# The first group's query and key rows taken from the split buffer itself, and the modulation's gate rows made between score tiles

## The chip, the core and the metric

The kernel runs on one core of one Trainium2 chip. Its five engines work side by side: TensorE (PE, matrix products into PSUM), VectorE (DVE), ScalarE (ACT), GpSimd (POOL) and SyncE (SP, which here only starts transfers). The metric is the device time of one execution in microseconds, of which the median of several runs is taken. The program is written out by hand, one instruction stream for each engine; the streams meet at semaphores.

## The reference

A transformer block with adaptive layer norm, for a batch of 4 sequences of 1024 tokens with 256 features, 16 heads of 16 features each:

```python
mod = (_silu(L0_c) @ L0_wmod).reshape(L0_c.shape[0], 6, 1, -1)
sa, ca, ga, sb, cb, gb = (mod[:, 0], mod[:, 1], mod[:, 2], mod[:, 3], mod[:, 4], mod[:, 5])
ga = (2 * (ga >= 0) - 1) * jnp.maximum(jnp.abs(ga), 0.25)
gb = (2 * (gb >= 0) - 1) * jnp.maximum(jnp.abs(gb), 0.25)
h = _layernorm(x, axis=-1) * (1 + ca) + sa
x = x + ga * _L0_attn_ref(h, ...)          # softmax attention; the first key's weight is halved
h = _layernorm(x, axis=-1) * (1 + cb) + sb
x = x + gb * _L0_ffn_ref(h, ...)           # a gated recurrence over the batch, then an output layer
```

Inside the attention, `scores = Q K^T / 4` for every head, `probs = softmax(scores)`, and `out = probs V`. The four factors `sa, ca, sb, cb` are used as columns (one value per feature on a partition), the two gates `ga, gb` as rows (the same 256 values on all partitions).

## The kernel before

**Work and stages.** The batch is worked through one sequence at a time. The heads form 8 groups of two. A score tile is 128 queries by 512 keys for one head; a step is four such tiles (two heads, two halves of the keys), and a group takes 8 steps. Each score is computed twice. First `max_scores` makes a tile with the queries on the partitions, and DVE reduces it to one maximum per query (`maximum`, line 820). Later `exponents` makes it with the keys on the partitions and the maxima included, and ACT takes the exponential. The maxima run `LEAD` = 13 steps ahead of the exponentials. So ahead of the first exponential 13 score steps stand alone: all 8 of group 0 and 5 of group 1. This text numbers them 0 to 12. Step 13 is the first that also has exponentials.

**The stack.** Queries and keys are made transposed, in tiles of 128 features by 512 tokens: `qk` tiles 0 and 1 are the queries of heads 0 to 7 for the first and second half of the tokens, 2 and 3 the keys, 4 to 7 the same for heads 8 to 15. ACT moves such a tile from PSUM into `whole`, which has two places. DVE (tiles 0 to 3) or POOL (4 to 7) splits it into a rounded part and a rest, in `parts`, which also has two places: tile k uses place k % 2, so split 2 overwrites what split 0 left. SP stores both parts to `halves` in memory. A score tile reads the `stack`: for each head of a group 48 rows, three blocks of 16, each a part of the query or of the key. A group's stack is loaded from `halves` by 12 transfers of 64 KB (`load_stack`). There are four slots; group g uses slot g % 4.

**The opening.** For the first sequence all this comes before any score tile, in the order of the list `PROLOGUE`: columns of the modulation (`modT` 0), transposed features (`hT`), `qk` 0 to 3, the values (`v`), more columns (`modT` 1), the gate rows (`mod_rows` 0 to 3, eight matmuls each in the trace), `qk` 4 to 7, `from_c0` (three tiles of one-column products) and the transpose of the first maxima (`maxT`). Of these 26 entries the first `BESIDE_SCORES` = 18 run one after the other; the rest stand one by one behind score steps, the last one (`maxT`) behind step 10. A tile goes to a PSUM bank by its place in the list; the entries behind score steps use the four banks that the exponentials take later, so the score tiles keep their three banks for themselves.

**Who waits for whom around the change.** The first score tile waits on `stack_in[0]` for 12 loads of group 0. Six of them (keys) are issued by SP in `load_stack(before, 5)`, six (queries) by ACT, both once all four stores of `qk` 0 to 3 have landed. ACT's gate-row copies (line 749) stand behind its six issues. A score tile's bank is free when DVE has reduced it, so with three banks the fourth tile of a step waits for the first maximum. The transposed maxima travel from `maxT` by an ACT copy and two SP transfers to the stack, and only then may the exponentials start.

## Time and profile before

| | |
|---|---|
| Median of 3 runs | 1095.49 us (1092.52 to 1096.87) |
| The profiled execution | 1099.42 us, its span 1097.6 us |
| PE busy | 1028.6 us, 94% of the span |
| DVE busy | 865.7 us, 79% |
| ACT busy | 658.1 us, 60% |
| POOL busy | 284.5 us, 26% |
| Chain that ended last, by engine | PE 79%, DVE 15%, issue 2%, DMA 2%, ACT 1% |

The span runs from the first to the last instruction; the rest of an execution's time lies around it. A busy share is a mean over the whole span, while the change touches the first 90 us, so the stretches there have to be read by themselves.
### The profile page before, as it was taken

Reading aid. Unit: us, or ns where it says so; the run is one execution under the profiler, and the core shown is the slowest. Engines: PE = TensorE matmul, PEld = TensorE weight load, DVE = VectorE, ACT = ScalarE, POOL = GpSimd, SP = SyncE. Lnnn points to the kernel's source line nnn. Section 1 sums busy time; section 2 is a strip of 40 time slices with the busy share of each in tenths; the row PEclk is TensorE's granted clock in tenths of the full one; section 3 lists DMA queues with packets and bytes.
Section 4 is the critical chain, followed back from the end, with each engine's and each line's share of the span. In section 5 each row is a group of like instructions: output and inputs, shape, how many; then the busy total and the mean of one; then the engine's idle time right before and its main releaser. Section 6 shows DMA issues by size and latency. Waiting matters only on the chain.

```text
span 1097.6 us, 16533 instructions
## 1 busy us (share of the span) xinstructions
PE 1028.6 (94%) x5840; PEld 511.8 (47%) x5840; DVE 865.7 (79%) x1658; ACT 658.1 (60%) x1231; POOL 284.5 (26%) x280
## 2 busy tenths in 40 slices
PE   5899999999999999999999999999999999999882
PEld 4653445433344454444344455555344345555771
DVE  6589978899989888888899887676879997612768
ACT  3106776777767767667657767555667776565231
POOL 4200235950233422000433412100430011103424
PEclk9958999999989999999899999999889999999996
DMA  6833123121412421112212412110212110004203
GB/s 250 173 100 71 30 84 121 40 61 36 112 30 69 126 88 44 40 62 78 55 31 88 141 53 57 30 60 21 74 29 69 31 31 2 20 21 190 89 20 134
DMA packets 58146, 78.56 MB, mean 72 GB/s; under 512 B 20816, under 2 KB 39120, under 8 KB 57040
## 3 DMA queue, kind: packets, MB, share of 16 engines
q1 hardware_dynamic: 57872, 77.11, 24.0%
q8 instruction: 47, 0.77, 0.3%
q10 hardware_dynamic: 192, 0.39, 0.3%
q14 instruction: 35, 0.29, 0.1%
HBM read 44.97 MB, written 27.26 MB: 66 GB/s over the span
## 4 chain that ended last, share of the span: by engine, by line
PE 79%; DVE 15%; issue 2%; DMA 2%; ACT 1%; DVEq 0%; ACTq 0%; SPq 0%; POOL 0%
PE acc L485 21%; PE scores L443 16%; PE scoresT L466 16%; DVE max_half L820 8%; PE scoresT L500 5%; PE scoresT L502 4%; PE scoresT L501 4%; PE scoresT L510 2%; PE scoresT L519 2%; PE scoresT L512 2%; PE scoresT L511 2%; PE scoresT L546 1%; PE scores L500 1%; PE scores L502 1%; PE scores L501 1%
## 5 line engine op out<-in xcount | busy, mean ns | idle before, releaser
L820 DVE TENSOR_REDUCE max_half<-scores 128x1 f32<-128x512 f32 x1024 | 644.1, 684 | 135.1 <-PE scores L443 134.2
L702 ACT ACTIVATE probs<-scoresT 128x512 f32<-128x512 f32 x1024 | 546.5, 601 | 206.9 <-PE scoresT L466 206.0
L443 PE MATMUL scores<-stack 48*128 48x512 f32 x1024 | 298.8, 446 | 22.9 <-DVE max_half L820 19.0
L485 PE MATMUL acc<-probs,v_now 128*32 128x512 f32 x2048 | 279.8, 619 | 0.0
L466 PE MATMUL scoresT<-stack 51*128 51x512 f32 x1024 | 264.2, 485 | 2.3 <-ACT probs L702 1.9
L466 PEld LDWEIGHTS scoresT<-stack 51*128 51x128 f32 x1024 | 106.8, 188 | 223.6 <-ACT probs L702 180.0
L443 PEld LDWEIGHTS scores<-stack 48*128 48x128 f32 x1024 | 143.4, 192 | 139.0 <-DVE max_half L820 120.5
L485 PEld LDWEIGHTS acc<-probs,v_now 128*32 128x32 f32 x2048 | 41.0, 109 | 80.7 <-issue 51.5
L1168 POOL TENSOR_SCALAR f_hi<-whole 128x512 fp32r<-128x512 f32 x36 | 22.3, 621 | 168.6 <-ACT whole L735 120.8
L500 PE MATMUL scoresT<-f_hi,w_hi 128*128 128x512 f32 x134 | 59.8, 446 | 4.2 <-DVE f_lo L890 4.2
L1265 POOL TENSOR_SCALAR cell<-cell_sum 128x1024 f32<-128x1024 f32 x6 | 6.3, 1048 | 197.6 <-DVE cell_sum L915 197.6
L502 PE MATMUL scoresT<-f_hi,w_lo 128*128 128x512 f32 x134 | 53.4, 398 | 0.0
L501 PE MATMUL scoresT<-f_lo,w_hi 128*128 128x512 f32 x134 | 53.2, 397 | 0.0
L763 ACT ACTIVATE gates<-scoresT,cols 128x512 f32<-128x512 f32 x24 | 16.6, 690 | 53.6 <-PE scoresT L502 53.6
L510 PE MATMUL scoresT<-w_hi,f_hi 128*128 128x256 f32 x160 | 48.1, 301 | 0.0
L1170 POOL TENSOR_TENSOR f_lo<-whole,f_hi 128x512 fp32r<-128x512 f32 x36 | 46.1, 1281 | 3.0
L1159 POOL TENSOR_SCALAR parts<-whole 128x512 fp32r<-128x512 f32 x28 | 17.4, 621 | 110.8 <-ACT whole L744 102.6
L511 PE MATMUL scoresT<-w_lo,f_hi 128*128 128x256 f32 x160 | 44.5, 278 | 0.0
L512 PE MATMUL scoresT<-w_hi,f_lo 128*128 128x256 f32 x160 | 44.4, 277 | 0.0
L1231 POOL TENSOR_TENSOR rstd<-var_eps,minus_half 128x4 f32<-128x4 f32 x16 | 16.4, 1022 | 99.0 <-DVE var_eps L859 98.5
L744 ACT ACTIVATE whole<-scoresT,cols 128x512 f32<-128x512 f32 x31 | 21.4, 690 | 33.8 <-PE scoresT L502 33.8
L500 PEld LDWEIGHTS scoresT<-f_hi,w_hi 128*128 128x128 f32 x134 | 25.5, 190 | 27.0 <-issue 18.9
(196 smaller groups left out, 1035.8 us busy)
## 6 DMA issues: line engine op xcount, KB each, us to landing
stack<-halves SPq DMA_DIRECT2D x378, 64.0 KB, 2.9
halves<-parts SPq DMA_DIRECT2D x32, 512.0 KB, 2.8
x<-in_x SPq DMA_DIRECT2D x4, 1024.0 KB, 7.7
xn<-in_x SPq DMA_DIRECT2D x3, 1024.0 KB, 5.8
x_spill<-x SPq DMA_DIRECT2D x3, 1024.0 KB, 4.6
pre_spill<-attn SPq DMA_DIRECT2D x12, 256.0 KB, 2.0
stack<-pre_spill SPq DMA_DIRECT2D x3, 1024.0 KB, 7.6
probs<-x_spill SPq DMA_DIRECT2D x12, 256.0 KB, 9.9
```

Source lines behind the costliest of these rows:

```text
L443: mm(scores[m % BANKS][:, :], q_of(slot, h)[0:STACK, kt * P:(kt + 1) * P], k_of(slot, h)[0:STACK, kh * HALF:(kh + 1) * HALF], start=True, ...
L466: mm(take_turn(ph, 4 * i + n)[:, :], k_of(slot, h)[0:ROWS, kt * P:(kt + 1) * P], q_of(slot, h)[0:ROWS, qh * HALF:(qh + 1) * HALF], start=T ...
L485: one = mm(acc[j:j + 32, :], v_now[:, kt, head * VW:head * VW + 32], probs[:, step % (LAG + 1), h, qh * HALF:(qh + 1) * HALF], start=(kt = ...
L500: mm(dst, w1, hi[:, dt, :], start=begin, stop=False)
L501: mm(dst, w1, lo[:, dt, :], start=False, stop=False)
L502: one = mm(dst, w2, hi[:, dt, :], start=False, stop=end)
L510: mm(by_token(dst)[:, c, :], f_hi[:, dt, t], w_hi[:, u, dt, :], start=(dt == 0), stop=False)
L511: mm(by_token(dst)[:, c, :], f_hi[:, dt, t], w_lo[:, u, dt, :], start=False, stop=False)
L512: one = mm(by_token(dst)[:, c, :], f_lo[:, dt, t], w_hi[:, u, dt, :], start=False, stop=(dt == DT - 1))
L702: run(probs[:, step % (LAG + 1), h, qh * HALF:(qh + 1) * HALF], scoresT[ph.turn(m)[0]], ACT.Exp).then_inc(exp_done, 1)
L820: v.tensor_reduce(max_half[:, hp % 2, col:col + 1], scores[m % BANKS][:, :], AX.X, ALU.max).then_inc(scores_used, 1)
L1170: g.tensor_tensor(f_lo[:, dt, half], whole[:, k % 2, :], f_hi[:, dt, half].bitcast(F32), ALU.subtract).then_inc(split_features, 1)
```

## The change

Three things change. First, the six loads of each `qk` tile 0 to 3 that group 0 needs (three blocks for each of two heads) go from `parts` to the stack, half a row of 512 tokens each (`stack_directly`, issued by SP); a new set of semaphores `direct_in` counts them. The stores to `halves`, which the other groups still need, are issued by ACT, and splits 2 to 5 wait for the direct loads of the tile whose place they overwrite as well as for the store. ACT's six loads from memory are dropped, as are SP's six for group 0. Second, the list has `qk` 4 to 7 and `from_c0` ahead of `mod_rows`, and only the first 14 entries run before the score steps. Third, the first score tile waits for the 24 direct loads and for the last `qk` and `v` tiles to have been read.

```diff
--- before.py
+++ after.py
@@ -188,8 +188,8 @@
 
 
 PROLOGUE = planned(("modT", [0]), ("hT", range(4)), ("qk", range(4)), ("v", range(4)), ("modT", [1]),
-                   ("mod_rows", range(4)), ("qk", range(4, 8)), ("from_c0", range(GATES)), ("maxT", [GROUPS - 1]))
-BESIDE_SCORES = 18
+                   ("qk", range(4, 8)), ("from_c0", range(GATES)), ("mod_rows", range(4)), ("maxT", [GROUPS - 1]))
+BESIDE_SCORES = 14
 FIRST_MAXT = STEPS - LEAD + KT + 2
 TAIL = planned(("norm", [0]), ("oT", range(4)), ("wo", range(4)), ("h2T", [0, 1]), ("gate", range(3)),
                ("h2T", [2, 3]), ("gate", range(3, 6)), ("pre", [0, 1]), ("gate", range(6, 9)), ("fin", [0, 1]),
@@ -352,6 +352,7 @@
         dve_read = sem("dve_read")
         sums_inverted = sem("sums_inverted")
         stack_in = [sem(f"stack_in{s}") for s in range(RING)]
+        direct_in = [sem(f"direct_in{k}") for k in range(4)]
         v_in = [sem(f"v_in{c}") for c in range(len(V_CHUNKS))]
         v_added = sem("v_added")
         stats_ready = [sem(f"stats_ready{n}") for n in range(2)]
@@ -421,6 +422,11 @@
 
             return ap.rearrange("p (c e) -> p c e", c=2)
 
+        def spilled_parts(b, k):
+            et, which, th = k // 4, k // 2 % 2, k % 2
+            return halves[bass.ds(b, 1), which, :, et * P:(et + 1) * P, th * HALF:(th + 1) * HALF].rearrange(
+                "o c p t -> p (o c) t")
+
         def tokens(ap):
             return ap.rearrange("(n p) d -> p n d", p=P)
 
@@ -437,7 +443,11 @@
                 h, kh = S_ORDER[n]
                 if (kt, n) == (0, 0):
 
-                    pe.wait_ge(stack_in[slot], 16 * len(BLOCKS) * (2 * ph.b + hp // RING + 1))
+                    loads = 2 * ph.b + hp // RING + (0 if slot == 0 else 1)
+                    wait_past(pe, stack_in[slot], 16 * len(BLOCKS) * loads)
+                    if (slot, loads) == (0, 0):
+                        for k in range(4):
+                            pe.wait_ge(direct_in[k], 16 * len(BLOCKS) // 2)
 
                 wait_past(pe, scores_used, freed(m, 4 * (STEPS * ph.b + LEAD) + m))
                 mm(scores[m % BANKS][:, :], q_of(slot, h)[0:STACK, kt * P:(kt + 1) * P],
@@ -652,16 +662,17 @@
                     pe.wait_ge(w_split, 1)
                 if (name, k) == ("v", 0):
                     pe.wait_ge(w_split, 2)
-                if (name, k) == ("mod_rows", 0):
-                    pe.wait_ge(silu_ready, 2)
                 fill(before, name, k)
-            wait_read(before, "mod_rows", 3)
+            wait_read(before, "qk", 3)
+            wait_read(before, "v", 3)
             for i in range(STEPS - LEAD, STEPS):
                 for n in range(4):
                     max_scores(before, i, n)
                 m = BESIDE_SCORES + i - (STEPS - LEAD)
                 if m < len(before.plan) - 1:
                     _, name, k = before.plan[m]
+                    if (name, k) == ("mod_rows", 0):
+                        pe.wait_ge(silu_ready, 2)
                     fill(before, name, k)
                 if i == FIRST_MAXT:
 
@@ -782,14 +793,10 @@
             act.wait_ge(biases_ready, 1)
             for _, name, k in before.plan:
                 evacuate(before, name, k)
-                if (name, k) == ("qk", 3):
-                    for n in range(2):
-                        act.wait_ge(parts_out[n], 32)
-                    part_of = halves[0].rearrange("k c (g h d) t -> k c g h d t", g=GROUPS, h=2)
-                    for block, h, qk, part in BLOCKS:
-                        if qk == 0:
-                            act.dma_start(head_rows(h, block * DK, DK, 0, qk),
-                                          part_of[qk, part, 0, h]).then_inc(stack_in[0], 16)
+                if name == "qk" and 1 <= k <= 3:
+                    for n in (k - 1,) if k < 3 else (2, 3):
+                        act.wait_ge(split_done, n + 1)
+                        act.dma_start(spilled_parts(0, n), parts.bitcast(F32)[:, n % 2, :, :]).then_inc(parts_out[n % 2], 16)
             steps(first, False)
             for b in range(1, BATCH - 1):
                 steps(mid(b), True)
@@ -871,6 +878,8 @@
 
                 dve.wait_ge(act_read, ph.read("qk", k))
                 wait_past(dve, parts_out[k % 2], 16 * (k // 2))
+                if k >= 2:
+                    dve.wait_ge(direct_in[k - 2], 16 * len(BLOCKS) // 2)
                 src, hi, lo = whole[:, k % 2, :], parts[:, k % 2, 0, :], parts[:, k % 2, 1, :]
                 v.tensor_copy(hi, src).then_inc(split_seq, 1)
                 dve.wait_ge(split_seq, k + 1)
@@ -1105,7 +1114,7 @@
                     split_maxima(before, GROUPS - 1, 2)
                 for n in range(4):
                     maximum(before, i, n)
-                _, name, k = before.plan[BESIDE_SCORES + min(i - (STEPS - LEAD), 7)]
+                _, name, k = before.plan[min(BESIDE_SCORES + i - (STEPS - LEAD), len(before.plan) - 1)]
                 if name == "from_c0":
                     evacuate(before, name, k)
                 if (hp, kt) == (GROUPS + 1, 0):
@@ -1155,6 +1164,8 @@
                 n, m = k, 8 * (ph.b + 1) + k
                 pool.wait_ge(act_read, ph.read("qk", k))
                 wait_past(pool, parts_out[n % 2], 16 * (4 * (ph.b + 1) + n // 2))
+                if ph.b < 0 and n < 6:
+                    pool.wait_ge(direct_in[n - 2], 16 * len(BLOCKS) // 2)
                 src, hi, lo = whole[:, n % 2, :], parts[:, n % 2, 0, :], parts[:, n % 2, 1, :]
                 g.tensor_scalar(hi, src, 1.0, 0.0, ALU.mult, ALU.add).then_inc(split_seq, 1)
                 pool.wait_ge(split_seq, m + 1)
@@ -1352,7 +1363,7 @@
                 wait_past(sp, scoresT_full, 4 * KT * (GROUPS * ph.b + hp))
                 part_of = halves[bass.ds(nb, 1)].rearrange("o k c (g h d) t -> (o k) c g h d t", g=GROUPS, h=2)
                 for block, h, qk, part in BLOCKS:
-                    if (ph.by_turns, h3, qk) == (True, 0, 0):
+                    if (ph.by_turns, h3) == (True, 0):
                         continue
                     r = block * DK
                     sp.dma_start(head_rows(h, r, DK, slot, qk), part_of[qk, part, h3, h]).then_inc(stack_in[slot], 16)
@@ -1373,10 +1384,17 @@
                                  ).then_inc(max_loaded, 16)
 
             def store_parts(ph, k):
-                et, which, th = k // 4, k // 2 % 2, k % 2
                 sp.wait_ge(split_done, 8 * (ph.b + 1) + k + 1)
-                dst = halves[bass.ds(ph.b + 1, 1), which, :, et * P:(et + 1) * P, th * HALF:(th + 1) * HALF]
-                sp.dma_start(dst.rearrange("o c p t -> p (o c) t"), parts.bitcast(F32)[:, k % 2, :, :]).then_inc(parts_out[k % 2], 16)
+                sp.dma_start(spilled_parts(ph.b + 1, k), parts.bitcast(F32)[:, k % 2, :, :]).then_inc(parts_out[k % 2], 16)
+
+            def stack_directly(k):
+
+                which, th = k // 2, k % 2
+                sp.wait_ge(split_done, k + 1)
+                for block, h, qk, part in BLOCKS:
+                    if qk == which:
+                        sp.dma_start(head_rows(h, block * DK, DK, 0, qk)[:, th * HALF:(th + 1) * HALF],
+                                     parts.bitcast(F32)[h * DK:(h + 1) * DK, k % 2, part, :]).then_inc(direct_in[k], 16)
 
             def load_residual(ph):
 
@@ -1454,7 +1472,7 @@
             load_weights(2)
             sp.wait_ge(ones, 1)
             for k in range(4):
-                store_parts(before, k)
+                stack_directly(k)
             load_stack(before, 5)
             sp.wait_ge(ones, 2)
             load_stack(before, 6)
```

What the change moves, by the order of the instructions. On PE, from the second column tile of the modulation (`scoresT2<-silu`) to the first score tiles, before:

```order
L607 MATMUL scoresT2<-silu,probs 128x4 x7
L613 MATMUL scoresT3<-probs 128x256 [waits act_read,silu_ready]
L613 MATMUL scoresT3<-probs 128x256 x3
L613 MATMUL scores0<-probs 128x256 [waits act_read]
L613 MATMUL scores0<-probs 128x256 x3
L613 MATMUL scores1<-probs 128x256 [waits dve_read]
L613 MATMUL scores1<-probs 128x256 x3
L613 MATMUL scores2<-probs 128x256 [waits dve_read]
L613 MATMUL scores2<-probs 128x256 x3
L443 MATMUL scores0<-stack 128x512 [waits stack_in0,act_read]
L443 MATMUL scores1<-stack 128x512
```

and with the change:

```order
L617 MATMUL scoresT2<-silu,probs 128x4 x7
L453 MATMUL scores0<-stack 128x512 [waits direct_in1,direct_in2,direct_in0,direct_in3,dve_read,act_read]
L453 MATMUL scores1<-stack 128x512
L453 MATMUL scores2<-stack 128x512
L453 MATMUL scores0<-stack 128x512 [waits scores_used]
L510 MATMUL scoresT2<-f_hi,w_hi 128x512 [waits split_features,dve_read]
```

The four gate-row tiles (from `probs`, where the modulation's weights lie) have left this place, and the first score tile stands directly behind the column tile, with other waits.

On PE in step 10 and at the transpose of the maxima behind it, with the change:

```order
L453 MATMUL scores1<-stack 128x512 [waits scores_used]
L453 MATMUL scores2<-stack 128x512 [waits scores_used]
L453 MATMUL scores0<-stack 128x512 [waits scores_used]
L453 MATMUL scores1<-stack 128x512 [waits scores_used]
L623 MATMUL scoresT0<-probs 128x256 [waits dve_read]
L623 MATMUL scoresT0<-probs 128x256 x3
L559 MATMUL scoresT1<-ident_bf,max_parts 48x128 [waits act_read,max_split,dve_read]
L453 MATMUL scores2<-stack 128x512 [waits scores_used]
```

The same place before:

```order
L443 MATMUL scores1<-stack 128x512 [waits scores_used]
L443 MATMUL scores2<-stack 128x512 [waits scores_used]
L443 MATMUL scores0<-stack 128x512 [waits scores_used]
L443 MATMUL scores1<-stack 128x512 [waits scores_used]
L549 MATMUL scoresT1<-ident_bf,max_parts 48x128 [waits act_read,max_split,dve_read]
L443 MATMUL scores2<-stack 128x512 [waits scores_used]
```

In the same way a gate-row tile (from `probs`) has come behind the four score tiles of each of the steps 7 to 9. The transpose stands behind the last one and, with the same kinds of wait, now waits for ACT to have read that tile.

On SP, behind the loads of the weights, before:

```order
L1379 DMA halves<-parts 128x2x512 [waits split_done,ones]
L1379 DMA halves<-parts 128x2x512 [waits split_done] x3
L1358 DMA stack<-halves 16x1024 [waits parts_out1,parts_out0]
L1358 DMA stack<-halves 16x1024 x5
L1358 DMA stack<-halves 16x1024 [waits ones]
L1358 DMA stack<-halves 16x1024 x11
L1364 DMA v_now<-v_next 128x8x170 [waits dve_read,filled_once]
```

and with the change, from the last of four sixes of direct loads on (the three ahead of it read alike):

```order
L1396 DMA stack<-parts 16x512 [waits split_done]
L1396 DMA stack<-parts 16x512 x5
L1369 DMA stack<-halves 16x1024 [waits ones,parts_out1,parts_out0]
L1369 DMA stack<-halves 16x1024 x11
L1375 DMA v_now<-v_next 128x8x170 [waits dve_read,filled_once]
```

Four stores and six loads of group 0 have become 24 small loads, in four sixes that each wait for a split; group 1's loads follow, and wait for the stores that ACT now issues.

## Rows read from the trace of the kernel before

**Rows 1.** The page: the span; the granted clock in 40 equal slices (tenths).

```profile
span 1097.6 us, 16533 instructions
...
PEclk9958999999989999999899999999889999999996
```

**Rows 2.** PE's timeline: start us, us, engine line op out<-in xcount [idle before <-releaser].

```profile
31.49 1.84 PE L607 MATMUL scoresT<-silu,probs 128*128 128x4 f32 x16
...
35.01 5.34 PE L613 MATMUL scores<-probs 128*128 128x256 f32 x24
42.01 0.73 PE L443 MATMUL scores<-stack 48*128 48x512 f32 x3 [1.66 <-DMA stack<-halves]
...
43.69 0.50 PE L500 MATMUL scoresT<-f_hi,w_hi 128*128 128x512 f32 x1
...
45.28 0.73 PE L443 MATMUL scores<-stack 48*128 48x512 f32 x3
...
55.18 0.73 PE L443 MATMUL scores<-stack 48*128 48x512 f32 x3
...
57.87 0.88 PE L443 MATMUL scores<-stack 48*128 48x512 f32 x3
...
61.37 1.22 PE L443 MATMUL scores<-stack 48*128 48x512 f32 x3
...
63.66 1.86 PE L589 MATMUL scoresT<-cols,cell 128*128 128x1 f32 x8
65.46 1.22 PE L443 MATMUL scores<-stack 48*128 48x512 f32 x3
...
75.86 0.30 PE L549 MATMUL scoresT<-ident_bf,max_parts 128*48 128x128 bf16 x1
...
1072.38 5.82 PE L599 MATMUL scores<-cell_sum,cell 128*128 128x256 f32 x16 [5.11 <-issue]
```

**Rows 3.** The chain that ended last, 22 to 43 us: start us, us, what.

```profile
29.42 3.90 DMA halves<-parts
...
35.67 6.21 DMA stack<-halves
```

**Rows 4.** Timeline of SP's issues, then a row of ACT's.

```profile
23.50 6.28 SPq L1379 DMA_DIRECT2D halves<-parts  x4
33.38 8.55 SPq L1358 DMA_DIRECT2D stack<-halves  x18
...
40.38 0.59 ACT L749 COPY mod_rows<-scores 128x512 f32<-128x512 f32 x1 [1.14 <-PE scores L613]
```

**Rows 5.** DVE's timeline: a split, a v tile, and the maxima.

```profile
22.26 0.42 DVE L875 CAST parts<-whole 128x512 fp32r<-128x512 f32 x1
22.71 0.69 DVE L877 TENSOR_TENSOR parts<-whole,parts 128x512 fp32r<-128x512 f32 x1
...
31.69 0.69 DVE L943 TENSOR_TENSOR v_next<-scoresT,rows 128x512 f32<-128x512 f32 x1 [0.19 <-PE scoresT L512]
...
66.28 2.48 DVE L820 TENSOR_REDUCE max_half<-scores 128x1 f32<-128x512 f32 x4 [0.56 <-PE scores L443]
...
72.01 9.79 DVE L820 TENSOR_REDUCE max_half<-scores 128x1 f32<-128x512 f32 x16
82.68 2.49 DVE L820 TENSOR_REDUCE max_half<-scores 128x1 f32<-128x512 f32 x4 [0.89 <-PE scores L443]
```

**Rows 6.** Windows: stretch, its us, busy of each engine, PEclk, DMA, GB/s.

```profile
60.00:66.00 6.00, 5.65 (x21) 4.42 (x22) 3.70 (x8) 0.00 (x0) 0.00 (x0) 0.50 0.79 152
...
538.00:547.50 9.50, 9.50 (x37) 3.33 (x36) 6.08 (x13) 4.54 (x9) 1.90 (x2) 0.50 0.01 3
...
1067.30:1072.30 5.00, 0.00 (x0) 0.00 (x0) 4.97 (x5) 0.00 (x0) 3.25 (x1) 0.76 0.31 105
...
1077.00:1078.00 1.00, 1.00 (x6) 0.72 (x4) 1.00 (x3) 0.51 (x1) 0.00 (x0) 1.00 1.01 337
```

**Rows 7.** The page's DMA issues: xcount, KB each, median us to landing.

```profile
pre_spill<-attn SPq DMA_DIRECT2D x12, 256.0 KB, 2.0
```

## The prediction

> **What bounds the kernel now.** I read the page first: PE is busy nearly everywhere but in its first slices, and the row of the granted clock has a 5 and an 8 in its third and fourth slices, 55 to 110 us, just behind the first score tiles [rows 1]. The change touches only that opening, so PE's timeline came next [rows 2]. There the reader sees the last products of the first batch end by 31.49, two column tiles of the modulation (1.84 us), four row tiles `mod_rows` without a pause until 40.35 (the last three 5.34 us), 1.66 us of waiting for the stack, and the first score tile at 42.01. From there 13 score steps follow, of four score tiles each, and behind each of the first seven stands one other tile: qk 4 to 7 in steps 0 to 3, `from_c0` in steps 4 to 6. Step starts are 42.01, 45.28, ..., 55.18, 57.87, 61.37, 65.46.
>
> Third, the chain of waits and SP's timeline for what the first score tile waits on [rows 3, 4]: the last split, a store to memory of 3.90 us from 29.42, six loads that ACT issues, and 6.21 us until the last of these lands at 41.88. So PE is not the bound there: the four row tiles lie under the trip through memory, and all but 1.66 us of that trip is covered.
>
> Fourth, DVE [rows 5]: from 66.28 to 81.80 its maxima run without a break, six steps (7 to 12) in 15.52 us, 2.59 each. In those steps PE has time to spare, though its clock is granted at 0.50 from 60 us on, the 1.2 GHz level [rows 6].
>
> **The change part by part.** *(a) The first stack rows come straight from the split buffer.* The store and the load drop out of the path. In their place SP issues 24 loads of 32 KB, six behind each of the splits 0 to 3. Split 0 ends at 23.40 (22.71 + 0.69) [rows 5] and SP then issues at 23.50. SP's 18 loads in 8.55 us give 0.475 us an issue [rows 4], so 24 take 11.4 us: issue sets the pace unless the splits fall behind. They nearly do: the half of the buffer that split 2 writes must now be out of both the store (issued by ACT) and the six direct loads. How long a direct load takes to land no row shows. From below: 2.0 us, the median of the stores of 256 KB [rows 7]; from above: 3.90, the crowded store on the chain [rows 3]. I take 2.4, nearer to 2.0, since it moves an eighth of those 256 KB. Then the sixth load, issued at 23.50 + 5 x 0.475 = 25.9, lands at 28.3; split 2 runs to 29.5 (0.42 + 0.69 and gaps [rows 5]); the twelfth, issued at 28.7, lands at 31.1 and split 3 ends at 32.3. SP reaches load 18 at 32.05 and so waits 0.3. The last issue is at 34.7, the landing at 37.1, the first score tile 0.13 later: 37.2. Gain **4.8 us** (5.2 with 2.0 us, 3.3 with 3.90).
>
> DVE's four v tiles move behind the later split 3: four at 0.69 and one small one, from 32.3 to about 35.2 [rows 5]. PE asks for them only at the first score tile, two us later; no cost. Behind the wait on SP stand group 1's 12 loads, now issued from about 36 to 42, and the v moves; their reader is step 8, some 25 us later. The stores of qk 4 to 7 stand behind the v moves as before. No cost, with that cover.
>
> *(b) PE has nothing to do from 33.33 to 37.2.* The rows that covered the trip are gone, and ahead of the gap stand 1.84 us of matmuls only four columns wide. When PE stood still for 5.11 us ahead of 1072.38, the granted clock averaged 0.76 over that stretch [rows 6], and the 16 matmuls behind it took 5.82 us, 0.36 each, against 5.34 / 24 = 0.22 for those of the same shape in the row tiles [rows 2]; at 1077 the clock was full again [rows 6]. I expect the lower level at the first score tile. What it costs is read from steps 4 to 6: beside a `from_c0` tile a step takes 2.69 at full clock (55.18 to 57.87; tile 0.98), and 4.09 at the lower level (61.37 to 65.46; tile 1.80, 63.66 to 65.46) [rows 2]. Without the tile that is 1.71 and 2.29. A qk tile is 1.59 (43.69 to 45.28), at half clock 2 x 1.59 at most: a step of 5.4 instead of 3.29. With one step at the lower level this is **+2.0 us**; bounds 0 (the clock stays) and +4.2 (two steps).
>
> The Trainium skill, page "TensorE: Matmul & The Clock Gate", section "HAM oscillation — how this bites in real kernels", tells of matmul bursts which restart at the lower level each time they have waited for a DMA, and advises to close such waits: a rule against opening this gap. Not every gap here does so: the 1.66 us ahead of 42.01 left the first score tiles at full speed. By the rule the sum holds the 2.0 us, without it the sum would be 2.0 us lower.
>
> *(c) Steps 4 to 6* keep their order. The clock falls there before (0.50 from 60 us on), and I leave it so; cost 0. If it stayed up, 0.8 + 1.4 = 2.2 us would be saved (3.50 and 4.09 against 2.69).
>
> *(d) The row tiles stand behind the score tiles of steps 7 to 10.* Each is 5.34 / 3 = 1.78 us at full clock [rows 2], 3.57 at half. A step with one takes 1.71 + 1.78 = 3.49, or 2.29 + 3.57 = 5.86, where DVE alone needs 2.59: what hid the tile was the trip through memory, and here nothing hides it. So +0.90 or +3.27 a step. In step 10 the transpose of the maxima (75.86, 0.30 us) moves behind row tile 3 and waits until ACT has copied it: 0.59 for the copy [rows 4], about 0.95 with the transpose and hand-overs, which the next score tiles wait out. I take step 7 at the lower level (the state in which step 6 leaves it), the clock back ahead of step 8's row tile (2.29 + 1.78 = 4.07), steps 9 and 10 at full: 5.86 + 4.07 + 3.49 + 4.44 + 2 x 2.48 = 22.8 instead of 15.52: **+7.3 us**. Bounds: +4.4 at full clock throughout, +14 at the lower level throughout. Behind row tile 3 lie some six us of thin work again (steps 11 and 12), so steps 13 to 15 start at the lower level as they do now: 0.
>
> Sum: -4.8 + 2.0 + 7.3 = **+4.5 us**. The profiled execution took 1099.42 us, of which 1097.6 are the span; with the change 1103.9. It lies 3.9 us above the median of the runs, 1095.49; on that median the forecast is **1100.0 us**. Half a per cent, 5.5 us, is about what a measurement of this kernel can tell from no change: "within" means 1090.0 to 1101.0.
>
> **The rivals.** *Slower: the clock stays low through steps 7 to 10.* One mechanism: row tiles alternate with 48-row score tiles, and such a mixture has stayed at 0.50 for 9.5 us on end (538 to 547.5) [rows 6]. Against it: matmuls of the row tiles' own shape brought the clock back by 1077 [rows 2, 6]. Price: 4 x 3.27 + 1.2 = +14 instead of 7.3, hence +11; it decides from the point where step 8's row tile also runs at half clock (+1.8): with that alone the sum is +6.3, and the time passes 1101.
>
> *Close to none: the gap leaves the clock alone, and step 7's tile brings it back at once.* For it: no fall is seen at 40.4 to 42.0. With half of step 7's tile at either level the six steps cost 4.8 + 2 x 3.49 + 4.44 + 2 x 2.48 - 15.52 = +5.7, and -4.8 + 0 + 5.7 = +0.9: 1096.4.
>
> *Faster: the clock never falls in the opening.* -4.8 - 2.2 + 4.4 = -2.6, and with it steps 13 to 15 lose their waits on PE (0.89 at 82.68 [rows 5] and two smaller), about -2 more: 1091. Against it: steps 4 to 6 are the ones in which it fell.
>
> *The direct loads are no faster:* beside four stores of 512 KB they land as late as the loads of before (6.21): first score tile near 41, gain 1.0, sum +8.3: 1103.8. Against it: the slowest of those stood among 24 loads of 64 KB, half of them issued within 3 us from two engines; the direct ones are half as large and spread over 11 us.
>
> *Issue costs next to nothing.* Then the splits would end as early as now, and the first score tile would wait only for PE itself at 33.4, without a gap: -8.6 + 7.3 = -1.3, 1094.2. The 18 loads at 0.475 us each [rows 4] speak against it. The Trainium skill, page "DMA: Bandwidth & Descriptors", section "Issuing engines are not separate DMA queues", calls the time that it takes to initiate a DMA usually small beside the DMA itself; by that rule this rival would be the forecast.
>
> **How the numbers follow.** Forecast (sum between +2.5 and +6.5): 0.50; clock low through the row tiles: 0.19; close to none: 0.17; clock never falls: 0.07; loads no faster: 0.05; issue free: 0.02. Slower by over 0.5%: all of the second and fifth, and a quarter of the first: 0.36. Faster by over 0.5%: the fourth case, where it comes with a little more, 0.04. Within: 0.60. The likeliest case's own range is 1098 to 1102; to leave out no more than 2 in 10 I go down past the close-to-none case and up into the slow one: 1093 to 1106.
>
> **What would show it.** Right: the first score tile near 37 us, waiting on a load from `parts`; 24 SP loads spaced 0.47 us; a granted clock of 0.50 before 40 us; a step 7 of nearly 6 us with DVE idle; step 13 at about 86 us instead of 81.85; nothing behind it changed. Wrong: a first score tile after 39 or before 36; score steps 0 and 1 at 3.3 us; row tiles at 1.8 us in step 7 or at 3.5 us in steps 9 and 10.

## The result, and the profile after

The changed kernel takes **1108.12 us** (median of 4 runs, 1105.93 to 1114.63), the kernel before, run beside it, 1096.18 us (1092.52 to 1100.29). The ratio is 1.0105, 95% interval 1.0071 to 1.0140: slower by one per cent, 12 us. The prediction was wrong: 1100.0 us was expected, and 1108 lies outside of the range 1093 to 1106. The profiled execution took 1105.93 us. Medians here are of all runs; the ratios and their intervals leave out the slow ones, those over 1.5 per cent above the fastest of their kernel.

The page of the changed kernel, as [rows 1]:

```profile
span 1104.3 us, 16546 instructions
...
PEclk9677999999999999999999999999889999999996
```

The second slice (28 to 55 us) now has a 6 where it had a 9: the clock is down in the opening, ahead of the score tiles and in the first two steps. SP's timeline of the changed kernel, as [rows 4]:

```profile
23.49 17.34 SPq L1396 DMA_DIRECT2D stack<-parts  x24
40.93 5.60 SPq L1369 DMA_DIRECT2D stack<-halves  x12
```

24 direct loads in 17.34 us: 0.72 us each, with some 0.04 us between two of them. DVE's timeline shows the splits that wait for the place in `parts`, and the chain of waits shows two of the loads' issues (the second a long one) and the last load's landing:

```profile
29.56 0.43 DVE L884 CAST parts<-whole 128x512 fp32r<-128x512 f32 x1 [4.21 <-DMA stack<-parts]
...
34.45 0.43 DVE L884 CAST parts<-whole 128x512 fp32r<-128x512 f32 x1 [3.73 <-DMA stack<-parts]
```

```profile
28.70 0.59 SPq L1396
29.34 1.23 SPq L1396
...
40.23 1.94 DMA stack<-parts
```

Splits 2 and 3 wait for the direct loads to land, but they are done by 30.7 and 35.6, ahead of SP's thirteenth and nineteenth load, at 32.7 and 36.5; SP itself never waits for them. What sets the pace is the issue alone. PE's timeline of the changed kernel, as [rows 2] (the fences leave out the qk tiles, which stand behind the score tiles of steps 0 to 3):

```profile
31.48 1.84 PE L617 MATMUL scoresT<-silu,probs 128*128 128x4 f32 x16
42.31 1.22 PE L453 MATMUL scores<-stack 48*128 48x512 f32 x3 [8.99 <-DMA stack<-parts]
...
47.44 1.22 PE L453 MATMUL scores<-stack 48*128 48x512 f32 x3
...
52.53 0.74 PE L453 MATMUL scores<-stack 48*128 48x512 f32 x3
...
72.00 3.78 PE L623 MATMUL scoresT<-probs 128*128 128x256 f32 x8
...
77.67 1.99 PE L623 MATMUL scoresT<-probs 128*128 128x256 f32 x8
...
87.61 0.24 PE L559 MATMUL scoresT<-ident_bf,max_parts 128*48 128x128 bf16 x1 [0.68 <-ACT mod_rows L760]
```

The first score tile stands at 42.31, where it stood at 42.01, with 8.99 us of nothing ahead of it. Three score tiles take 1.22 us in steps 0 and 1 and 0.74 in step 2: half the clock, then all of it. Step 7's row tile takes 3.78 us, step 8's 1.99. The windows of the changed kernel (columns as in [rows 6]) show the granted clock beside it:

```profile
33.00:41.00 8.00, 0.33 (x3) 0.24 (x3) 4.05 (x9) 0.00 (x0) 0.00 (x0) 0.65 0.44 128
41.00:42.30 1.30, 0.00 (x0) 0.02 (x1) 0.00 (x0) 0.00 (x0) 0.00 (x0) 0.50 0.36 84
42.30:52.50 10.20, 9.51 (x20) 5.21 (x20) 4.97 (x8) 0.69 (x1) 1.89 (x2) 0.51 0.73 183
...
70.00:76.00 6.00, 5.65 (x14) 3.30 (x13) 2.67 (x5) 0.18 (x1) 0.00 (x0) 0.50 0.01 3
76.00:90.00 14.00, 11.02 (x42) 6.42 (x40) 9.75 (x19) 2.42 (x5) 0.00 (x0) 0.99 0.00 1
```

The table below is worked out from DVE's timelines: when the first maximum of step 0 starts, how long each step takes from its first maximum to that of the next, and when step 13 comes. It holds the experiments too, which the sections below explain; the ratio is that to the kernel before, run beside each. Us, from one profiled execution of each kernel; in v2 to v4 other tiles stand beside these steps.

| kernel | step 0 at | steps 0, 1, 2, 3 | 4, 5, 6 | 7, 8, 9, 10 | step 13 at | ratio, 95% interval |
|---|---|---|---|---|---|---|
| before | 42.5 | 3.29 3.31 3.29 3.31 | 2.69 3.79 4.08 | 2.63 3.10 2.39 2.52 | 82.7 | |
| after | 43.1 | 5.16 4.80 3.30 3.30 | 2.69 4.09 4.08 | 5.97 3.63 3.63 4.55 | 94.1 | 1.0105 (1.0071 to 1.0140) |
| e1 direct only | 43.6 | 4.01 5.15 3.30 3.30 | 2.69 4.05 4.08 | 2.63 3.10 2.39 2.52 | 86.6 | 1.0021 (0.9976 to 1.0066) |
| e2 rows only | 44.6 | 5.16 5.15 3.30 3.29 | 2.69 3.65 4.08 | 6.01 5.51 3.62 4.54 | 97.4 | 1.0071 (1.0043 to 1.0099) |
| e3 two queues | 38.9 | 5.09 3.30 3.30 3.30 | 2.68 4.03 4.09 | 6.00 3.64 3.62 4.54 | 88.2 | 1.0004 (0.9976 to 1.0032) |
| e4 gap filled | 43.5 | 3.30 3.30 3.30 3.30 | 2.70 4.08 4.09 | 6.01 3.62 3.64 4.55 | 91.2 | 1.0062 (1.0034 to 1.0091) |
| e6 rows dealt out | 43.5 | 5.15 5.13 3.30 3.30 | 2.69 4.09 4.09 | 7.49 7.49 7.50 8.46 | 108.0 | 1.0162 (1.0120 to 1.0204) |
| v1 before, dealt out | 42.3 | 5.99 6.05 6.05 6.05 | 4.76 4.93 4.93 | 2.62 3.10 2.39 2.51 | 97.5 | 1.0021 (0.9984 to 1.0058) |
| v2 two queues, dealt out | 38.1 | 3.88 3.53 3.49 3.50 | 3.84 4.23 3.30 | 4.93 5.08 2.39 2.51 | 84.6 | 0.9949 (0.9927 to 0.9972) |
| v3 two queues, blocks | 38.5 | 4.33 4.86 3.29 3.30 | 3.63 3.64 2.69 | 4.09 4.15 2.39 2.51 | 83.1 | 0.9980 (0.9948 to 1.0011) |
| v4 two queues, mixed | 38.1 | 3.31 2.68 4.37 4.09 | 5.15 4.09 4.95 | 3.63 3.63 2.40 2.52 | 84.6 | 1.0033 (1.0006 to 1.0060) |

Step 13 comes 11.4 us later, and the columns say from where: +0.6 at the first maximum, +3.4 in steps 0 to 3 (16.56 against 13.20), +0.3 in 4 to 6, +7.1 in 7 to 10 (17.78 against 10.64). Executions also differ ahead of everything that the change touches: split 0 ends at 23.4 in both kernels here, but at 24.2 in e1 and 25.4 in e2, and their later times hold that shift.

**Behind step 13.** The two profiled spans differ by 6.7 us only, the medians by 11.9. A landmark for every group is SP's transfer of the maxima. Of the kernel before, and then of the changed kernel, three of the 32 groups:

```profile
301.43 1.51 SPq L1371 DMA_DIRECT2D stack<-max_rows  x2
...
334.14 1.50 SPq L1371 DMA_DIRECT2D stack<-max_rows  x2
...
571.32 1.48 SPq L1371 DMA_DIRECT2D stack<-max_rows  x2
```

```profile
313.43 1.50 SPq L1382 DMA_DIRECT2D stack<-max_rows  x2
...
343.27 1.48 SPq L1382 DMA_DIRECT2D stack<-max_rows  x2
...
577.77 1.48 SPq L1382 DMA_DIRECT2D stack<-max_rows  x2
```

The distance between the two is 12.0 us at the first of these, then 9.1, then 6.5, and 6.7 at the end. In this one execution the kernel before lost 2.9 us in the group from 301 and 2.7 more by 571. Its windows there show the lower clock for a while (0.66 and 0.66; in the changed kernel 1.00 from 312 to 322 us and 0.89 from 541.5 to 556.5, the same work by the landmarks):

```profile
300.00:310.00 10.00, 9.55 (x41) 3.49 (x42) 7.48 (x15) 4.83 (x10) 1.89 (x2) 0.66 0.01 2
535.00:550.00 15.00, 13.96 (x62) 5.02 (x60) 11.37 (x21) 8.01 (x16) 4.16 (x5) 0.66 0.01 2
```

So the opening made the changed kernel 11.4 us late in this pair of executions, of which 6.7 were left at the end. That the medians differ by 11.9, nearly the same, is in part luck: of the kernels below e2 is 14.7 us late at step 13 and 8.1 in the medians, e3 5.5 and 2.7, v1 14.8 and 1.8. The medians of the kernel before were themselves 1096.2 to 1101.4 us in five sessions. What the change costs up to step 13 is shown step by step; how much of such a delay reaches the end is not.

### The profile page after: what moved, and what is told of

Read it like the earlier page. It is cut to its first block, busy times and chain, and to the rows that moved or that the text cites. A ratio compares the mean times of both kernels' runs of the same rounds, so it can differ in the third digit from the quotient of the medians.

```text
span 1104.3 us, 16546 instructions
## 1 busy us (share of the span) xinstructions
PE 1025.6 (93%) x5840; PEld 512.0 (46%) x5840; DVE 865.8 (78%) x1658; ACT 656.9 (59%) x1231; POOL 284.0 (26%) x280
## 4 chain that ended last, share of the span: by engine, by line
PE 79%; DVE 14%; issue 2%; SPq 2%; DMA 1%; ACT 1%; DVEq 0%; POOL 0%; ACTq 0%
PE acc L495 20%; PE scores L453 16%; PE scoresT L476 16%; DVE max_half L827 7%; PE scoresT L510 5%; PE scoresT L512 4%; PE scoresT L511 4%; PE scoresT L520 2%; PE scoresT L529 2%; PE scoresT L522 2%; PE scoresT L521 2%; SPq L1396 1%; PE scoresT L556 1%; PE scores L510 1%; PE scoresT L623 1%
## 5 line engine op out<-in xcount | busy, mean ns | idle before, releaser
L453 PE MATMUL scores<-stack 48*128 48x512 f32 x1024 | 295.4, 442 | 31.7 <-DVE max_half L827 20.4
```

What stands on the lines that cost most here:

```text
L453: mm(scores[m % BANKS][:, :], q_of(slot, h)[0:STACK, kt * P:(kt + 1) * P], k_of(slot, h)[0:STACK, kh * HALF:(kh + 1) * HALF], start=True, ...
```

## Which half of the change costs the time

**Theory**: moving the rows costs some 7 us, since nothing covers them in steps 7 to 10; the gap they leave costs some 3 more by the clock; and the direct way gains nothing, since its issue is slow. **Rival**: the direct loads are at fault, and the rows' new place is all but free. The two halves were run apart. First the direct loads with the rows back in their old place (the waits that belong to the order of the list move with it, and are left out here):

```diff
-                   ("qk", range(4, 8)), ("from_c0", range(GATES)), ("mod_rows", range(4)), ("maxT", [GROUPS - 1]))
-BESIDE_SCORES = 14
+                   ("mod_rows", range(4)), ("qk", range(4, 8)), ("from_c0", range(GATES)), ("maxT", [GROUPS - 1]))
+BESIDE_SCORES = 18
```

> The direct loads alone: the gate rows stand ahead of the score tiles again. Theory (the loss is the rows' new place; an issue of a direct load takes 0.6 to 0.7 us, so the direct way is no earlier than memory): the first score tile at 42.3 us as in the changed kernel, but at full clock, steps 0 to 3 of 3.3 us, step 13 at 82 us; the time is that of before within 2 us. Rival (the direct loads themselves hold up splits, stores and the v moves): the time stays 8 to 12 us above before.

PE's timeline of this kernel:

```profile
43.13 0.73 PE L453 MATMUL scores<-stack 48*128 48x512 f32 x3 [1.83 <-DMA stack<-parts]
```

Measured: 1099.23 us, 1.0021 (0.9976 to 1.0066), not told apart from before. The first score tile still waits for a direct load, at 43.13. Steps 7 to 10 are those of the kernel before to 0.01 us. One thing was not foreseen: the clock falls in steps 0 and 1 although PE had waited only 1.83 us (4.01 and 5.15 us a step). It falls again at 62.9 us and stays at 0.50 until 107.3 (59.5 to 90.2 in the kernel before), and by SP's landmarks this execution was 8.3 us behind the kernel before at 206 us, and 2.5 ahead of it at the end. Then the rows alone, with the way through memory:

```diff
-                   ("mod_rows", range(4)), ("qk", range(4, 8)), ("from_c0", range(GATES)), ("maxT", [GROUPS - 1]))
-BESIDE_SCORES = 18
+                   ("qk", range(4, 8)), ("from_c0", range(GATES)), ("mod_rows", range(4)), ("maxT", [GROUPS - 1]))
+BESIDE_SCORES = 14
```

> The rows' move alone, the stack loaded by way of memory as before. Theory: the same loss as the whole change, 10 to 12 us above before: first score tile at 42.0 after some 8.7 us without work on PE, steps 0 and 1 of 5.1 us, rows' steps of 3.6 to 6 us. Rival (direct loads are at fault): within 3 us of before.

PE's timeline of this kernel, the first score tiles and the first three row tiles:

```profile
43.81 1.22 PE L443 MATMUL scores<-stack 48*128 48x512 f32 x3 [8.27 <-DMA stack<-halves]
...
73.40 3.78 PE L613 MATMUL scoresT<-probs 128*128 128x256 f32 x8
...
79.41 3.57 PE L613 MATMUL scoresT<-probs 128*128 128x256 f32 x8
...
84.61 1.99 PE L613 MATMUL scoresT<-probs 128*128 128x256 f32 x8
```

Measured: 1106.65 us, 1.0071 (1.0043 to 1.0099), 8.1 us above the kernel before where 10 to 12 were expected. The rows alone carry most of the loss, with the two low steps behind the gap and 9.1 us more in steps 7 to 10 (here the clock came back one step later). Step 13 comes at 97.4, later even than in the changed kernel, though its split 0 ended 2.0 us later too. The rival falls.

## What the gap and the issue are worth

The issue was shared: SP and ACT each issue the loads of one of the two heads, and SP the stores (the new function, shortened; SP and ACT call it in place of what they issued).

```diff
+        def direct_loads(eng, k, head):
+            which, th = k // 2, k % 2
+            for block, h, qk, part in BLOCKS:
+                if (qk, h) == (which, head):
+                    eng.dma_start(...).then_inc(direct_in[k], 16)
```

> The changed kernel with the direct loads of the second head issued by ACT and the stores by SP again, so that each engine issues 12 direct loads. Theory (issue sets the first score tile): it comes at 36 us instead of 42.3, and the time falls by 5 to 7 us against the changed kernel, more if the shorter gap spares the clock (up to 10); about 2 to 6 us above before. Rival (landing or the splits set it, issue is hidden): the first score tile stays within 1.5 us of 42.3 and the time of the changed kernel.

PE's timeline of this kernel; then the summaries, by line, of the direct loads' issues (ns min/median/max, first and last start):

```profile
38.08 1.22 PE L460 MATMUL scores<-stack 48*128 48x512 f32 x3 [3.81 <-DMA stack<-parts]
```

```profile
L434 ACTq DMA_DIRECT2D stack<-parts x12: 518/646/1416, 24.6 to 35.7; - x12
L434 SPq DMA_DIRECT2D stack<-parts x12: 508/590/1381, 25.1 to 35.4; - x12
```

Each issue costs what it cost, but two engines do them side by side: the first score tile comes at 38.08 instead of 42.31 (36 was expected), and step 13 5.8 us earlier than in the changed kernel (only one step at the lower clock, behind a shorter gap). 1101.24 us, 1.0004 (0.9976 to 1.0032): the loss is gone from the time, with no gain, though step 13 still comes 5.5 us later than before. The Trainium skill, page "Perfetto Trace Analysis", section "DMA Optimizations", says that where an issuing engine is busy with descriptors it may help to balance transfers over the engines that can issue them; here that brought the first score tile 4.2 us forward.

The gap was filled with matmuls whose result nobody reads:

```diff
+            pe.wait_ge(silu_ready, 2)
+            for n in range(18):
+                mm(by_token(acc)[:, n % 2, :], silu_wide[:, 0, 0, :], wmod[:, 0, 0:D], start=True, stop=True)
```

> The changed kernel with 8 us of idle matmuls (256 columns, into a PSUM bank that nobody reads then) in the gap ahead of the first score tile; they compute nothing that is used. Theory (the gap lowers the clock, which costs steps 0 and 1 about 1.8 us each): steps 0 and 1 take 3.3 us instead of 5.1, first score tile unchanged at 42.3, 3 to 4 us less than the changed kernel. Rival (steps 0 and 1 are slow from the transfers that run beside them): they stay at 5.1 us, no gain.

PE's timeline of this kernel:

```profile
33.33 8.02 PE L668 MATMUL acc<-probs 128*128 128x256 f32 x36
42.99 0.73 PE L453 MATMUL scores<-stack 48*128 48x512 f32 x3 [1.65 <-DMA stack<-parts]
```

The three score tiles take 0.73 us again, and steps 0 to 3 are 3.30 throughout: the 3.4 us were the gap's, by way of the clock. Steps 7 to 10 stay as they were in the changed kernel. 1105.4 us, 1.0062 (1.0034 to 1.0091): in the time this is not told apart from the changed kernel, whose interval was 1.0071 to 1.0140.

## Why an issue takes 0.59 us

The prediction took 0.475 us from loads out of memory. The next kernel is the changed one with 32 more loads behind its last store, when nothing else is in flight: from SBUF and from memory to SBUF, 16 rows of 2 KB and of 4 KB, eight of each.

```diff
+            for form, (n, rows_of) in enumerate(((HALF, probe[1]), (HALF, None), (2 * HALF, probe[1]), (2 * HALF, None))):
+                for i in range(8):
...
+                    sp.dma_start(probe[0][r:r + DK, 0:n], src).then_inc(probed, 16)
+                sp.wait_ge(probed, 16 * 8 * (form + 1))
```

> The changed kernel with 32 more loads by SP behind its last store, in four groups of eight, each group waited for before the next: 16 rows of 2 KB from SBUF to SBUF (the form of the direct loads), 16 rows of 2 KB from memory to SBUF, and the same two with rows of 4 KB. Nothing else is in flight there. Theory: an issue whose source is SBUF costs SP more, so both SBUF groups go at some 0.6 us an issue and both memory groups at 0.42 to 0.48. Rival: it is the size or the shape of the piece, then the two sources agree at each row length. Second rival: it is the traffic of the opening (stores and loads that are in flight beside them), then all four groups go at 0.48 or less here.

The summary of that line (ns min/median/max), and SP's timeline:

```profile
L1517 SPq DMA_DIRECT2D gates<-whole x16: 512/589/602, 1107.8 to 1123.9; - x16
L1517 SPq DMA_DIRECT2D gates<-in_w_all x16: 316/420/423, 1114.5 to 1129.4; - x16
```

```profile
1107.80 5.29 SPq L1517 DMA_DIRECT2D gates<-whole  x8
1114.50 3.60 SPq L1517 DMA_DIRECT2D gates<-in_w_all  x8
1119.51 4.94 SPq L1517 DMA_DIRECT2D gates<-whole  x8
1126.23 3.56 SPq L1517 DMA_DIRECT2D gates<-in_w_all  x8
```

0.589 us from SBUF to SBUF, 0.420 from memory to SBUF, at either row length and without traffic: between these two the theory holds, and both rivals fall. The source alone is not the rule: the stores of `parts`, from SBUF to memory, took 0.372. What stays of the 0.72 us in the changed kernel are gaps of 0.04 us and five issues of 0.8 to 1.23 us, some 2 us in all. Four of the five start 0.7 to 1.1 us behind one of ACT's four stores, as they do in e1 and e6; whether the stores cause them was not tested. And the trace of the kernel before had this to read. Its own summaries, by line, of three kinds of transfers:

```profile
L1371 SPq DMA_DIRECT2D stack<-max_rows x64: 698/715/911, 76.5 to 964.5; - x64
...
L1364 SPq DMA_DIRECT2D v_now<-v_next x16: 661/664/3629, 42.0 to 781.9; - x16
...
L1358 SPq DMA_DIRECT2D stack<-halves x378: 308/420/1792, 33.4 to 885.7; - x189
```

The first two go from SBUF to SBUF, at 0.66 us or more; the third, from memory, is the row that the prediction used. With 0.664 in place of 0.475 the same working gives a last issue at 23.50 + 23 x 0.664 = 38.8, a landing at 41.2 and a gain of 0.7 us instead of 4.8.

## Can the tiles beside the scores cost less?

It seemed that a row tile in one block behind four score tiles lets DVE run out of work, and that the same matmuls dealt out two by two would not (the middle of the edit):

```diff
+                each = -(-sum(op[0] == "mm" for op in ops) // 4)
                 for n in range(4):
                     max_scores(before, i, n)
+                    play(ops, each)
```

> The changed kernel, but the eight matmuls of each row tile are dealt out in steps 7 to 10, two behind each of the four score tiles, instead of all eight behind the fourth. The work and its order among tiles are the same. Theory: a row tile in one block lets DVE run out of score tiles, so a step costs PE's sum plus a drain; dealt out, steps 8 and 9 go from 3.63 us to PE's own sum or DVE's 2.6, at 2.7 to 3.5, step 7 from 5.97 to some 5.2, and step 13 comes 2 to 4 us earlier than in the changed kernel (91 instead of 94.1). Rival: PE's work sets these steps whatever its order, then the pitches stay at 5.97, 3.63, 3.63 and 4.55 and the time at 1108.

PE's timeline of this kernel at the start of step 7, and the window from there to the end of step 10:

```profile
70.42 0.79 PE L459 MATMUL scores<-stack 48*128 48x512 f32 x1
71.14 1.22 PE L476 MATMUL scoresT<-probs 128*128 128x256 f32 x2
72.29 0.79 PE L459 MATMUL scores<-stack 48*128 48x512 f32 x1
73.01 1.22 PE L476 MATMUL scoresT<-probs 128*128 128x256 f32 x2
```

```profile
70.00:102.00 32.00, 31.32 (x55) 13.57 (x54) 12.01 (x22) 2.60 (x5) 0.00 (x0) 0.50 0.01 1
```

It went the other way, further than either theory: 1120.96 us, 1.0162 (1.0120 to 1.0204). A score tile alone takes 0.79 us where three in a row take 1.22, two matmuls of a row tile 1.22 where eight take 3.78: every change from one kind to the other costs PE time. Such durations overlap, but the step shows it as well: at the same lower level step 7 takes 7.49 us here and 5.97 in the changed kernel. And in this mixture the clock stayed at 0.50 for all four steps. The same done to the kernel before:

> The kernel before, with the way through memory and the rows ahead of the scores, but every tile beside the scores of the opening (qk 4 to 7, from_c0) dealt out behind the four score tiles of its step. Theory: steps 0 to 3 cost 3.3 us there since the qk tile in one block stops DVE; dealt out they cost PE's sum or DVE's 2.6, at 2.6 to 3.3, and step 13 comes at 78 to 81 instead of 82.7, the time 2 to 4 us below the kernel before. Rival: the sum of PE's work sets the pitch, then 3.3 stays, and step 13 and the time stay as before.

Wrong as well: steps 0 to 3 take 6.05 us, at the lower clock, and step 13 comes 14.8 us later. Yet the time is 1103.14 us, 1.0021 (0.9984 to 1.0058); below is where its profiled execution made good a part of them.

Next came versions with two queues (SP and ACT both issue, as in e3) and two of the four row tiles in the wait for the loads; the other tiles stand beside steps 0 to 8, in three forms. Dealt out:

> The direct loads issued by SP and ACT together, with two row tiles ahead of the first score tile, in the wait for the loads, and the other beside-tiles (qk 4 to 7, the other two row tiles, from_c0) dealt out between the score tiles of steps 0 to 8. Theory: the direct way gains once its issue is split and its wait is covered by as much PE work as fits in it: first score tile at 38 us, steps 0 to 3 at 2.6 to 3.3, step 13 at 73 to 78 instead of 82.7, the time 5 to 9 us below the kernel before (1087 to 1091 where that takes 1096). Rival: the clock falls in these thin steps anyway, beside-tiles then cost twice as much, step 13 comes at 82 or later, and the time is that of the kernel before or above.

Measured: first score tile at 37.59, but then it was the change of kinds again, 3.5 us a step at full clock in steps 1 to 3, where the form in blocks below takes 3.3 at that level. The clock fell at 62.9 us, as the rival has it, with two steps of 4.93 and 5.08, and step 13 came at 84.6. The time was 1096.72 us, 0.9949 (0.9927 to 0.9972). In blocks:

> As the version with two queues whose tiles were dealt out (rows 0 and 1 ahead of the first score tile; then qk 4 to 7, rows 2 and 3, from_c0 beside steps 0 to 8), but each tile again in one block behind the four score tiles of its step. Theory: each change between score tiles and other matmuls costs PE time, so blocks are cheaper: steps 0 to 3 at 3.3 us, 4 and 5 at 3.6, 6 at 2.7, 7 and 8 at up to 4.1; with the first score tile at 38 step 13 comes at 79 to 81, where dealt out it came at 84.6, and the time is 3 to 5 us below that version and 8 to 10 below the kernel before. Rival: DVE waits for the blocks as PE waited in the dealt form, then step 13 stays at 84 to 85 and the time at 0.995 of the kernel before.

Measured: step 13 at 83.1, between theory and rival; steps 4 to 8 went as the theory has them, but steps 0 and 1 fell to the lower clock (4.33 and 4.86). 1093.74 us, 0.9980 (0.9948 to 1.0011). In blocks, the thin tiles (`from_c0`, products of one column) between the dense ones:

> As v3_two_queues_blocks, but the thin from_c0 tiles stand between dense ones: qk 4, from_c0 0, qk 5, from_c0 1, qk 6, from_c0 2, qk 7, rows 2 and 3 beside steps 0 to 8. Theory: the clock falls behind a stretch of thin steps, so with none next to another it stays at the upper level to the end of step 8: four steps at 3.3, three at 2.7, two at 3.6, step 9 starts at 66.5 to 68 and step 13 at 77 to 79. Rival: single thin steps bring it down as well, then the rows run at the lower level (5.9 us a step), and step 13 comes at 82 or later.

Measured: the clock fell in step 2, behind the first thin step, and step 13 came at 84.6; 1098.62 us, 1.0033 (1.0006 to 1.0060). The rival was right on the fall and on step 13; the rows themselves ran at the upper level again (3.63 us a step). As none of the three has step 13 ahead of the kernel before, two were timed again side by side:

> The version with two queues and its tiles dealt out, timed once more beside the kernel before. Its first interval was 0.9927 to 0.9972, with the kernel before at 1101.35 us in that session and at 1096 to 1098.5 in others, though its thirteenth step came 1.9 us later than before's. Theory: it is truly faster, 0.993 to 0.997 again. Rival: the gain was the scatter of the kernel before between sessions, then the interval holds 1.

> The version with two queues and its tiles in blocks, timed once more beside it. Its first interval was 0.9948 to 1.0011. Theory: blocks and dealt-out tiles make the same time, since step 13 comes at 83.1 and 84.6: within 0.3% of the dealt-out version, and both between 0.994 and 1.000 of the kernel before. Rival: the 1.5 us by which step 13 is earlier show in the time, then it is 1 to 2 us below the dealt-out version.

Dealt out: 1097.01 us, 0.9996 (0.9969 to 1.0023). In blocks: 1093.54 us, 0.9935 (0.9909 to 0.9961), step 13 at 82.6. So the first gain of the dealt-out form was not confirmed. The form in blocks had the lowest median in both of its sessions, by 0.2 per cent (not told apart from the kernel before) and by 0.65, and it was 3.5 us below the dealt-out form beside it, more than theory or rival had. But in the profiled execution that is not won in the opening. By SP's landmarks its second profiled execution is within 0.3 us of the kernel before up to 537 us; it gains 2.8 us from there to 571 and 6.7 from 763 to 825. The windows of the kernel before, then of the form in blocks:

```profile
760.00:800.00 40.00, 37.67 (x194) 15.57 (x198) 29.25 (x51) 24.95 (x49) 12.69 (x12) 0.83 0.20 52
```

```profile
760.00:800.00 40.00, 37.54 (x229) 16.28 (x229) 33.82 (x59) 28.48 (x57) 17.58 (x16) 1.00 0.22 62
```

The clock is the difference there, in code that the kernels share; and in the first profiled execution of the same form in blocks the 763 to 850 stretch went 3.1 us the other way. v1 made good 8.2 of its 14.8 us in such stretches. What decides in which of them the clock falls, and whether the opening has a part in it, stays open. So does why it fell in steps 0 and 1 behind 1.83 us of waiting (e1) and behind 0.68 (v3), and not behind 1.66 in the kernel before or behind 0.68 in v2.

## Why the prediction was wrong, step by step

- **(a) The direct loads: this step failed, in the size of one term.** Predicted was a first score tile at 37.2, 4.8 us gained; measured was 42.31, 0.3 lost. Landing was right (1.94 for the last load and a median of 2.4 us, 2.4 assumed), and so was "issue sets the pace". The price of an issue was wrong: 0.475 us were taken from loads out of memory, 0.72 were paid, 0.59 of it bare; 23 x 0.245 = 5.6 us. The 0.3 us that SP was to wait for split 3 did not come, as the splits kept ahead of the slower issue. The term had bounds for the landing only, and none for the issue; and the lower bound of the gain, 3.3, counts a landing of 3.90 once, where by the prediction's own chain it also holds up splits 2 and 3 and leaves about 1.8 (an estimate from the prediction's figures).
- **The rivals.** That the loads are no faster came nearest in the first score tile (near 41 for 42.31; its time, 1103.8, was too low), by another mechanism: it held late landings to be the cause, and they were not late. That the clock stays low came nearest in the time (+11 for +11.9), by luck: the row tiles of steps 8 to 10 ran at the upper level. That issue costs next to nothing was the farthest off in the first score tile (33.4). The rule that it drew on (the Trainium skill, "DMA: Bandwidth & Descriptors", "Issuing engines are not separate DMA queues") does not carry over to 24 small loads on one engine: one issue, 0.72 us, is less than one landing of 1.94 to 2.4, but the issues follow one another for 17.34 us while the landings overlap.
- **(b) The clock behind the gap: right in kind, small in size.** +2.0 predicted, +3.4 measured, within the bounds 0 to 4.2. The gap came to 9 us instead of 3.9, since (a) failed, and two steps ran at the lower level, not one (5.16 and 4.80 us, 5.4 expected). In e3 the gap was 3.81 us, and one step ran at the lower level, 5.09: the case that the prediction had in mind. e4 shows that it was the gap. The rule of the Trainium skill that the prediction names ("TensorE: Matmul & The Clock Gate", "HAM oscillation — how this bites in real kernels") agrees with that: 0.50 behind the wait of 8.99 us, 1.00 with it filled.
- **(c) Steps 4 to 6: right.** +0.3, 0 predicted; the clock fell there as before.
- **(d) The rows in steps 7 to 10: right**, +7.1 for +7.3. Step 7 took 5.97 us (5.86 expected), step 8 3.63 (4.07: the clock came back earlier in it), step 9 3.63 (3.49), step 10 4.55 (4.44), with 0.68 us of waiting for ACT's copy ahead of the transpose. e1 confirms it: with the rows ahead of the scores these steps take 10.64 us in all.
- **The sum**: predicted +4.5; measured +11.4 at step 13 and +11.9 in the medians. Of the 6.9 us between +4.5 and +11.4, 5.1 are (a), 1.7 (b) (1.4, and 0.3 by which the first maximum comes later behind a first score tile at the lower level), 0.3 (c), and -0.2 (d).
- **Chances and range**: 0.60 went to "within half a per cent" and 0.36 to slower by more than that, which came. The range rested on an issue time from a single row of another source, and it ended 2 us too low.

## What to carry to other kernels

Price a transfer's issue from a row with the same source and the same destination, and give it bounds like any other term: a cost that 24 instructions share decides the sum. A block of work that lies under a wait is free only there, and taking it out leaves a gap that the clock charges for as well; shorten the wait first, and see what then fits under it. And mixing two kinds of matmuls more finely did not fill PE better here: each change between them costs, and the mixture can go along with a low clock (0.50 for 32 us in e6; in v2 it stayed at 1.00 to 62.9 us).

## What the hardware showed that was not expected

- An issue of 16 rows by SP took 0.589 us from SBUF to SBUF and 0.420 from memory to SBUF, whether a row had 2 or 4 KB; stores from SBUF to memory took 0.372 (median of 32 in the kernel before).
- A lone score tile took 0.50 us at full clock (0.79 at the lower level), three in a row 0.73 (1.22). At the lower level the matmuls of a row tile start 0.43 us apart in one block (after), and the second of a dealt-out pair 0.59 behind the first (e6).
- Score tiles that alternate with pairs of matmuls of a row tile ran at 0.50 from 70 to 102 us (e6); with all eight in one block it was back early in step 8, at 76 us (after).
- Two executions of one kernel, the form in blocks, had spans of 1098.6 and 1088.1 us; by SP's landmarks 9.8 us of that arose between 763 and 850 us, where the clock fell in one and not in the other.
